# A vision block on 8 cores: loads, banks and the issue order of all five engines rearranged

**Profile.** One profiled execution on the slowest core, in us unless ns is written; L12 is line 12 of the kernel. 1 busy time (PEld: TensorE's weight loads), 2 busy tenths in 40 slices (PEclk: granted clock), 3 DMA queues, 4 the chain that ended last, 5 costly groups with the idle time before them and its releaser, 6 DMA issues.

```text
span 103.0 us, 1934 instructions; the slowest of 8 cores (101.2 to 103.0 us)
## 1 busy us (share of the span) xinstructions
PE 93.8 (91%) x605; PEld 78.8 (77%) x605; DVE 67.1 (65%) x162; ACT 65.3 (63%) x171; POOL 58.0 (56%) x77
## 2 busy tenths in 40 slices
PE   5988798999799999999969999999999997788974
PEld 5976687999799999999744667776765696567773
DVE  1020331000178999999899969999989998893970
ACT  4001133316799999999899999979319821656540
POOL 6304620000000499998939999979999993226600
PEclk9999999999999999999999999999999999999999
DMA  1989999999702500000893000000000000000011
GB/s 20 266 211 273 300 347 319 340 311 311 248 31 75 211 3 0 0 0 4 169 317 115 0 0 0 0 0 6 0 0 0 0 3 0 0 0 10 0 30 51
DMA packets 3276, 10.23 MB, mean 99 GB/s; under 512 B 417, under 2 KB 1233, under 8 KB 3138
## 3 DMA queue, kind: packets, MB, share of 16 engines
q1 hardware_dynamic: 3248, 10.07, 32.6%
q10 hardware_dynamic: 18, 0.03, 0.1%
HBM read 9.68 MB, written 0.44 MB: 98 GB/s over the span
## 4 chain that ended last, share of the span: by engine, by line
PE 69%; DVE 11%; DMA 9%; ACT 4%; issue 2%; SPq 1%; POOL 1%; DVEq 0%; ACTq 0%
PE ps L1088 16%; PE ps L1166 15%; PE ps L1198 13%; DMA xp<-x 9%; PE ps L1063 6%; PE ps L1100 5%; PE ps L1021 2%; PE ps L1038 2%; PE ps L1212 2%; DVE sm L988 2%; DVE rings L866 2%; PE ps L1111 1%; PE ps L1229 1%; PE ps L1145 1%; PE ps L1132 1%
## 5 line engine op out<-in xcount | busy, mean ns | idle before, releaser
L535 POOL TENSOR_TENSOR rings<-rings,Cs 128x408 f32<-128x408 f32 (+2 forms) x30 | 32.0, 1077 | 22.1 <-DVE rings L866 21.9
L866 DVE TENSOR_TENSOR_SCAN rings<-dec,ps 128x408 f32<-128x408 f32 (+2 forms) x30 | 30.7, 1051 | 1.2 <-PE ps L1166 0.4
L660 ACT ACTIVATE dec<-dlt,A 128x96 f32<-128x96 f32 (+1 forms) x96 | 28.9, 394 | 0.2 <-ACT cw L639 0.2
L1166 PE MATMUL ps<-rings,ident 128*128 128x255 f32 (+3 forms) x88 | 19.3, 369 | 0.2 <-ACT ps L671 0.2
L1166 PEld LDWEIGHTS ps<-rings,ident 128*128 128x128 f32 x88 | 15.4, 189 | 4.7 <-issue 1.3
L1088 PE MATMUL ps<-xinT,cw 128*128 128x128 f32 (+2 forms) x144 | 16.9, 277 | 0.4 <-ACT xinT L608 0.4
L1088 PEld LDWEIGHTS ps<-xinT,cw 128*128 128x128 f32 x144 | 16.5, 191 | 0.7 <-ACT xinT L608 0.7
L1198 PE MATMUL ps<-cw 85*128 85x425 f32 (+1 forms) x36 | 15.6, 547 | 1.0 <-DVE rings L866 1.0
L1021 PE MATMUL ps<-ones 128*128 128x128 f32 x90 | 13.5, 313 | 1.1 <-DVE ones L747 1.1
L1021 PEld LDWEIGHTS ps<-ones 128*128 128x128 f32 x90 | 13.1, 228 | 1.3 <-DVE ones L747 1.1
L1198 PEld LDWEIGHTS ps<-cw 85*128 85x128 f32 x36 | 6.4, 190 | 4.9 <-issue 4.5
(11 more groups left out here) (126 smaller groups left out, 118.3 us busy)
## 6 DMA issues: line engine op xcount, KB each, us to landing
cw<-conv_w SPq DMA_DIRECT2D x4, 576.0 KB, 13.9
Cs<-c_rows SPq DMA_DIRECT2D x2, 680.0 KB, 6.6
raw<-f_in SPq DMA_DIRECT2D x1, 1024.0 KB, 17.4
wdx<-w_dtx SPq DMA_DIRECT2D x1, 720.0 KB, 19.5
Cs<-c_rows SPq DMA_DIRECT2D x1, 612.0 KB, 4.9
wi<-w_in SPq DMA_DIRECT2D x1, 576.0 KB, 11.2
row<-rows SPq DMA_DIRECT2D x1, 544.0 KB, 20.5
head<-first SPq DMA_DIRECT2D x1, 525.5 KB, 7.6
```

Of the source, the lines that this page charges most:

```text
L535: product = pool.tensor_tensor(h, h, flat(Cs[t][:, s0:s0 + ns, :]), ALU.mult)
L660: last = act.activation(to, src, ACT.Exp, scale=A[:, c, s:s + 1])
L866: dve.tensor_tensor_scan(ring[k % RING][:, 0:n], flat(dec[g][:, c, TILES_OF[g].index(t), s0:s0 + ns, :]), w, 0.0, ALU.mult, ALU.add).then_ ...
L1166: last = pe.matmul(bank(b, nc_ * M[t], P, cs[0] * M[t]), ident[:], h[:, :, r * M[t]:(r + 1) * M[t]], start=False, stop=(end and r == left ...
```

**Old kernel.**

| | before |
|---|---|
| time, median of 3 runs | 104.74 us (104.55 to 106.54) |
| the profiled execution | 104.7 us; span of its slowest core 103.0 us, of the others 101.2 to 102.4 us |
| TensorE (PE) busy | 93.8 us (91%), granted clock 1.000 on every core |
| VectorE (DVE) busy | 67.1 us (65%) |
| ScalarE (ACT) busy | 65.3 us (63%) |
| GpSimd (POOL) busy | 58.0 us (56%) |
| chain that ended last | PE 69%, DVE 11%, DMA 9%, ACT 4% |

**Computes.**

```python
h = concat([cls_tok, patches @ conv_w + conv_b + pos])       # 128 images x 17 x 192
x_inner, z = split(layernorm(h) @ W_in)                        # 384 each
x_conv = silu(conv1d(x_inner, conv_w) + conv_b)                # 4 taps of 384 x 384
B, C = split(x_conv @ W_x)                                     # 16 states
delta = softplus(x_conv @ W_dt + b_dt)
h_t = exp(delta_t * A) * h_(t-1) + (delta_t * x_t) * B_t       # for each channel and state
y = (sum over states of h_t * C_t) + D * x_conv
h = h + layernorm2(y * silu(z) @ W_out)
# weight_quant: round(w / mean|w|) clipped to -1..1; activation_quant: 127 / max|x| of a row
g = bitlinear(layernorm(h), w_in); y = silu(gate) * up
h = h + bitlinear(y, w_out)
```

**Modification.**

- The second group's patches are loaded as two halves, `x10` and `x11`, and `emb(1)` runs as two halves too, each behind its own load. Tap 1 is loaded ahead of tap 2, and `dtx` (the weights of the step sizes, B and C) ahead of `raw1` (the feed-forward layer's).
- The first input product of group 0 (`xin`) and its copy (`x_inner`) go by thirds, each into a bank of its own. The convolution of group 0 runs tap by tap over all three output thirds, in three banks; its first product waits for each third of its input as it reads it.
- The sums of |w| (`weight_sums`) move from the early part of ScalarE's list to a place behind its last decays, `wsum` and `weight_scales` accordingly.
- States group (1, 1) is folded by pairs as well. Units 13, 25 and 27 are multiplied by C on VectorE instead of GpSimd.
- All four lists are new: among others `xin(1)` runs ahead of `bc(0)`, `root_x` ahead of `spread_d` on GpSimd, `gate(0)` and `up(0)` behind the last sums, and tile 1's `out_moments` and `out_normal`, and `first_scales(0)`, behind the last scan on VectorE.

```diff
-CONV = ([(0, 1), (0, 2), (0, 0), (1, 1), (1, 2), (1, 0), (0, 3), (1, 3), (2, 1), (2, 2), (2, 0), (2, 3)],
+CONV = ([(m, tap) for tap in (1, 2, 0, 3) for m in range(IC)],
...
-PAIRED = {(0, 1), (0, 3), (2, 0), (0, 0)}
+PAIRED = {(0, 0), (0, 1), (0, 3), (1, 1), (2, 0)}
...
-DVE_WEIGHED = set()
+DVE_WEIGHED = {13, 25, 27}
...
-SP_ORDER = ['in0', 'in1', 'x1', 'wi', 'tap2', 'tap1', 'tap0', 'tap3', 'raw1', 'dtx', 'raw2', 'wo', 'rows']
+SP_ORDER = ['in0', 'in1', 'x10', 'x11', 'wi', 'tap1', 'tap2', 'tap0', 'tap3', 'dtx', 'raw1', 'raw2', 'wo', 'rows']
...
 PE_BEFORE = {
-    0: [("warm", 12, 0, 7), ("emb", 0, 0, 0), ("warm", 2, 0, 7), ("emb", 0, 1, 0), ("emb", 1, 0, 5),
-        ("turnx", 0, 0, 4), ("turnx", 1, 0, 0), ("warm", 3, 0, 7), ("xin", 0, 0, 3), ("turnx", 2, 0, 6), ("conv", 0, 0, 3),
-        ("conv", 0, 1, 3), ("warm", 0, 0, 7), ("conv", 0, 2, 3), ("conv", 0, 3, 0), ("conv", 0, 4, 0),
-        ("conv", 0, 5, 0), ("conv", 0, 6, 3), ("w", 0, 0, 2)],
-    1: [("conv", 0, 7, 0), ("conv", 0, 8, 5), ("conv", 0, 9, 5), ("conv", 0, 10, 5), ("conv", 0, 11, 5),
-        ("warm", 0, 0, 1), ("dt", 0, 0, 3), ("bc", 0, 0, 1), ("xin", 1, 0, 5), ("dt", 0, 1, 3), ("warm", 0, 0, 7),
-        ("dt", 0, 2, 6), ("w", 1, 0, 2)],
-    2: [("dterm", 0, 0, 7), ("selB", 0, 0, 4), ("selC", 0, 0, 0), ("conv", 1, 0, 1), ("zero", 0, 0, 7),
-        ("zero", 0, 0, 7), ("conv", 1, 1, 1), ("conv", 1, 2, 1), ("conv", 1, 3, 1), ("w", 2, 0, 6)],
-    3: [("conv", 1, 4, 1), ("conv", 1, 5, 1), ("w", 3, 0, 5)],
-    4: [("zero", 0, 0, 7), ("conv", 1, 6, 1), ("w", 4, 0, 5)],
-    5: [("selB", 0, 1, 2), ("zero", 0, 0, 7), ("conv", 1, 7, 1), ("conv", 1, 8, 1), ("conv", 1, 9, 1),
-        ("conv", 1, 10, 1), ("conv", 1, 11, 1), ("w", 5, 0, 6)],
-    6: [("selB", 0, 2, 3), ("z", 0, 0, 4), ("z", 1, 0, 2), ("w", 6, 0, 5)],
-    7: [("wsum", 0, 0, 6), ("bc", 1, 0, 1), ("dt", 1, 0, 5), ("w", 7, 0, 4)],
-    8: [("selB", 0, 3, 3), ("w", 8, 0, 0)],
-    9: [("bT", 1, 0, 1), ("bT", 2, 0, 4), ("sum", 0, 0, 7), ("w", 9, 0, 0)],
-    10: [("sum", 1, 0, 7), ("sum", 2, 0, 7), ("turnu", 1, 0, 0), ("w", 10, 0, 1)],
-    11: [("turnu", 2, 0, 4), ("w", 11, 0, 1)],
-    12: [("w", 12, 0, 6)],
-    13: [("w", 13, 0, 2)],
-    14: [("w", 14, 0, 0)],
-    15: [("w", 15, 0, 3)],
-    16: [("w", 16, 0, 1)],
-    17: [("sum", 3, 0, 7), ("w", 17, 0, 4)],
-    18: [("w", 18, 0, 5)],
-    19: [("out", 0, 0, 2), ("w", 19, 0, 0)],
-    20: [("dterm", 1, 0, 7), ("w", 20, 0, 6)],
-    21: [("sum", 4, 0, 7), ("w", 21, 0, 3)],
-    22: [("w", 22, 0, 1)],
-    23: [("sum", 5, 0, 7), ("w", 23, 0, 2)],
-    24: [("w", 24, 0, 5)],
-    25: [("sum", 6, 0, 7), ("w", 25, 0, 1)],
-    26: [("turn1", 0, 0, 2), ("w", 26, 0, 4)],
-    27: [("zero", 1, 0, 7), ("out", 1, 0, 2), ("w", 27, 0, 6)],
-    28: [("dterm", 2, 0, 7), ("w", 28, 0, 5)],
-    29: [("sum", 7, 0, 7), ("w", 29, 0, 6)],
-    len(UNITS): [("gate", 0, 0, 4), ("up", 0, 0, 3), ("sum", 8, 0, 7), ("sum", 9, 0, 7), ("sum", 10, 0, 7),
-        ("out", 2, 0, 4), ("turn1", 1, 0, 3), ("turn2", 0, 0, 5), ("gate", 1, 0, 0), ("up", 1, 0, 6),
-        ("warm", 8, 0, 7), ("turn1", 2, 0, 2), ("gate", 2, 0, 3), ("up", 2, 0, 2), ("warm", 12, 0, 7),
-        ("ffn2", 0, 0, 5), ("turn2", 1, 0, 4), ("turn2", 2, 0, 2), ("turn2", 2, 1, 3), ("ffn2", 1, 0, 4),
-        ("ffn2", 2, 0, 0), ("warm", 8, 0, 7)],
+    0: [("warm", 12, 0, 7), ("emb", 0, 0, 3), ("warm", 2, 0, 7), ("emb", 0, 1, 3), ("emb", 1, 0, 5),
+        ("emb", 1, 1, 5), ("turnx", 0, 0, 2), ("turnx", 1, 0, 3), ("warm", 3, 0, 7), ("xin", 0, 0, 2),
+        ("xin", 0, 1, 5), ("xin", 0, 2, 1), ("conv", 0, 0, 0), ("conv", 0, 1, 6), ("conv", 0, 2, 4),
+        ("conv", 0, 3, 0), ("conv", 0, 4, 6), ("conv", 0, 5, 4), ("conv", 0, 6, 0), ("conv", 0, 7, 6),
+        ("conv", 0, 8, 4), ("conv", 0, 9, 0), ("conv", 0, 10, 6), ("conv", 0, 11, 4), ("turnx", 2, 0, 7),
+        ("dt", 0, 0, 3), ("dt", 0, 1, 4), ("dt", 0, 2, 6), ("xin", 1, 0, 7), ("bc", 0, 0, 1), ("w", 0, 0, 5)],
+    1: [("w", 1, 0, 1)],
+    2: [("conv", 1, 0, 3), ("conv", 1, 1, 3), ("selB", 0, 0, 4), ("selC", 0, 0, 0), ("w", 2, 0, 0)],
+    3: [("w", 3, 0, 4)],
+    4: [("w", 4, 0, 1)],
+    5: [("z", 0, 0, 7), ("selB", 0, 1, 6), ("selB", 0, 2, 2), ("conv", 1, 2, 3), ("conv", 1, 3, 3),
+        ("conv", 1, 4, 3), ("w", 5, 0, 0)],
+    6: [("conv", 1, 5, 3), ("conv", 1, 6, 3), ("conv", 1, 7, 3), ("w", 6, 0, 1)],
+    7: [("w", 7, 0, 4)],
+    8: [("conv", 1, 8, 3), ("conv", 1, 9, 3), ("conv", 1, 10, 3), ("conv", 1, 11, 3), ("z", 1, 0, 6),
+        ("dt", 1, 0, 3), ("selB", 0, 3, 6), ("bT", 1, 0, 1), ("bT", 2, 0, 0), ("bc", 1, 0, 4), ("w", 8, 0, 5)],
+    9: [("w", 9, 0, 2)],
+    10: [("dterm", 0, 0, 7), ("sum", 0, 0, 7), ("w", 10, 0, 1)],
+    11: [("sum", 1, 0, 7), ("turnu", 1, 0, 5), ("sum", 2, 0, 7), ("w", 11, 0, 5)],
+    12: [("w", 12, 0, 0)],
+    13: [("w", 13, 0, 4)],
+    14: [("w", 14, 0, 1)],
+    15: [("w", 15, 0, 5)],
+    16: [("w", 16, 0, 3)],
+    17: [("w", 17, 0, 0)],
+    18: [("sum", 3, 0, 7), ("w", 18, 0, 2)],
+    19: [("w", 19, 0, 4)],
+    20: [("out", 0, 0, 6), ("dterm", 1, 0, 7), ("turnu", 2, 0, 5), ("sum", 4, 0, 7), ("w", 20, 0, 3)],
+    21: [("w", 21, 0, 0)],
+    22: [("w", 22, 0, 5)],
+    23: [("w", 23, 0, 1)],
+    24: [("sum", 5, 0, 7), ("w", 24, 0, 3)],
+    25: [("w", 25, 0, 2)],
+    26: [("w", 26, 0, 0)],
+    27: [("sum", 6, 0, 7), ("w", 27, 0, 1)],
+    28: [("wsum", 0, 0, 4), ("dterm", 2, 0, 7), ("w", 28, 0, 5)],
+    29: [("w", 29, 0, 2)],
+    len(UNITS): [("out", 1, 0, 4), ("sum", 7, 0, 7), ("sum", 8, 0, 7), ("sum", 9, 0, 7), ("turn1", 0, 0, 2),
+        ("sum", 10, 0, 7), ("gate", 0, 0, 3), ("up", 0, 0, 2), ("out", 2, 0, 0), ("turn1", 1, 0, 1),
+        ("warm", 8, 0, 7), ("gate", 1, 0, 1), ("up", 1, 0, 5), ("turn1", 2, 0, 3), ("gate", 2, 0, 2),
+        ("up", 2, 0, 6), ("warm", 12, 0, 7), ("turn2", 0, 0, 2), ("turn2", 1, 0, 4), ("ffn2", 0, 0, 2),
+        ("turn2", 2, 0, 3), ("turn2", 2, 1, 6), ("ffn2", 1, 0, 5), ("ffn2", 2, 0, 3), ("warm", 8, 0, 7)],
 }
...
 DVE_BEFORE = {
     0: [("first_moments", 0), ("normalise", 0), ("first_moments", 1), ("normalise", 1), ("first_moments", 2),
-        ("normalise", 2), ("clamp_delta", 0, 0), ("make_delta", 0, 0), ("make_eye", 0), ("split_bc", 0),
-        ("clamp_delta", 0, 1), ("clamp_delta", 0, 2), ("make_delta", 0, 1), ("make_delta", 0, 2)],
-    8: [("split_bc", 1)],
-    9: [("clamp_delta", 1, 0)],
-    10: [("make_delta", 1, 0), ("weight_scales", 0)],
+        ("normalise", 2), ("make_eye", 0), ("clamp_delta", 0, 0), ("clamp_delta", 0, 1), ("clamp_delta", 0, 2),
+        ("make_delta", 0, 0), ("make_delta", 0, 1), ("make_delta", 0, 2), ("split_bc", 0)],
+    8: [("clamp_delta", 1, 0)],
+    9: [("split_bc", 1), ("make_delta", 1, 0)],
+    14: [("weigh_state", 13)],
     15: [("scan_out", 0)],
-    16: [("out_moments", 0)],
+    17: [("out_moments", 0)],
     18: [("out_normal", 0)],
-    21: [("first_scales", 0)],
-    24: [("scan_out", 1)],
-    26: [("out_moments", 1)],
-    29: [("out_normal", 1)],
-    len(UNITS): [("ffn_gate", 0), ("first_scales", 1), ("weigh", 0), ("scan_out", 2), ("ffn_amax", 0),
-        ("second_scales", 0), ("out_moments", 2), ("out_normal", 2), ("first_scales", 2), ("ffn_gate", 1),
-        ("ffn_gate", 2), ("ffn_amax", 1), ("second_scales", 1), ("ffn_amax", 2), ("second_scales", 2),
-        ("quantise_second", 2, 1), ("final", 0), ("keep_second", 2, 1), ("final", 1), ("final", 2)],
+    26: [("scan_out", 1), ("weigh_state", 25), ("weight_scales", 0)],
+    len(UNITS): [("weigh_state", 27), ("out_moments", 1), ("first_scales", 0), ("out_normal", 1), ("scan_out", 2),
+        ("first_scales", 1), ("ffn_gate", 0), ("out_moments", 2), ("out_normal", 2), ("first_scales", 2),
+        ("ffn_gate", 1), ("ffn_amax", 0), ("second_scales", 0), ("ffn_gate", 2), ("ffn_amax", 1),
+        ("second_scales", 1), ("ffn_amax", 2), ("second_scales", 2), ("quantise_second", 2, 1), ("final", 0),
+        ("keep_second", 2, 1), ("final", 1), ("final", 2)],
 }
...
 ACT_BEFORE = {
-    0: [("keep_embedding", 0), ("normal_T", 0), ("keep_embedding", 1), ("normal_T", 1), ("x_inner", 0),
-        ("conv_silu", 0, 0), ("conv_silu", 0, 1), ("weight_sums", 0), ("normal_T", 2), ("conv_silu", 0, 2),
-        ("softplus", 0, 0), ("weight_sums", 1)],
-    1: [("x_inner", 1), ("softplus", 0, 1), ("softplus", 0, 2), ("keep_c", 0, 0)],
-    3: [("weight_sums", 2)],
+    0: [("keep_embedding", 0), ("normal_T", 0), ("normal_T", 1), ("keep_embedding", 1), ("x_inner", 0, 0),
+        ("x_inner", 0, 1), ("x_inner", 0, 2), ("conv_silu", 0, 0), ("conv_silu", 0, 1), ("conv_silu", 0, 2),
+        ("normal_T", 2), ("softplus", 0, 0), ("softplus", 0, 1), ("softplus", 0, 2), ("x_inner", 1, 0)],
+    3: [("keep_c", 0, 0)],
     8: [("conv_silu", 1, 0), ("z_silu", 0), ("z_silu", 1)],
-    11: [("keep_b", 1), ("softplus", 1, 0)],
-    12: [("keep_b", 2)],
-    13: [("keep_uT", 1)],
-    14: [("keep_uT", 2)],
```

(71 more changed lines are left out.)

**Estimate beforehand.** The prediction took TensorE to bound the kernel from the second group's patches to the last sum. Its terms, 1.45 + 0.76 + 0.86 - 0.85 = 2.2 us, gave 102.5 us, range 101.0 to 104.2 us.

**After the run.** The kernel now needs 1.3% less time.

| | before | changed |
|---|---|---|
| time, median | 105.85 us over 20 runs beside the changed kernel's | 103.64 us over 20 runs |
| ratio | | 0.9866, 95% interval 0.9835 to 0.9898 |
| profiled execution | 104.7 us, span 103.0 us | 103.9 us, span 102.1 us |
| spans of the eight cores in it | 101.2 to 103.0 us, mean 101.85 | 98.8 to 102.1 us, mean 100.47 |
| granted TensorE clock | 1.000 on all eight | 0.983 on six, 1.000 on two |

The change is faster by 1.3%, where 2.1% was forecast (102.5 us against 104.74). In a second comparison, on the chip of the first experiments, the ratio was 0.9936 (0.9888 to 0.9984).

The account below looks back on a forecast made before the run.

Parts of the forecast that it names:

- the rest of the tail keeps its length: Tail: apart from the 0.85 us given back around VectorE's block for tile 1, its length was to stay unchanged.
- TensorE's list sets the time from the first loads to the last sum: From the second group's patches (11.25 us) to the last sum (86.06 us), TensorE was taken to bound the kernel.
- folding one more group of states by pairs: Scan stage: folding group (1, 1) takes away two of five identity matmuls of 0.379 us, gaining 0.76 us.
- tile 0's gate and up products behind the sums: Scan stage: moving these products from ahead of the last sums to behind them gains 0.86 us.
- 0.85 us are given back to VectorE's block for tile 1: Tail: tile 1's moments and normalisation now stand between VectorE's last scan and tile 2's output, costing 0.85 us.
- The start, 1.45 us: Start: load in halves and copy by thirds together gain 1.45 us; the convolution's work stays as it is.
- The halves of the patches' load: Start: three of six embedding products run before the second half of the load lands, gaining about 1.1 us.
- The thirds of the first product and its copy: Start: the 0.52 us copy is made by thirds behind the products, so perhaps 0.35 us of it vanishes.
- its taps, which the forecast took to land in time: Start: step weights and taps should land before they are needed in both orders, so their order gives little.

Follow-up runs that it names:

- the first experiments: Follow-up runs sharing one chip, beginning with the changed kernel run again without edit: 103.88 us against 104.65 for the kernel before, ratio 0.9936.

**Why the forecast gain came out too large.**

**Main cause.** The step that failed is that the rest of the tail keeps its length. The new order of TensorE's list has the 8 `warm` matmuls (work whose result nobody reads) ahead of tile 1's gate and up products instead of behind them. TensorE then stands idle for 1.55 us, and 0.49 us more shortly after, until tile 2's rows are quantised. On six of eight cores of the profile the granted clock falls from 1.00 to 0.50 around there, from 2.4 to 1.2 GHz. On the slowest core it is back by about 96 us, but the 12 `warm` matmuls in between, which stand ahead of the last transposes and products, take 4.47 us for 2.84. From the transpose of tile 2's rows to the end the changed kernel took 11.86 to 12.03 us on the six cores that fell and 10.46 and 10.62 us on the two that didn't; the kernel before took 10.79 us in the mean. With 6 more `warm` matmuls in the idle stretch none of 32 cores had a mean clock below 1, and the time was 101.48 us, ratio 0.974, where the changed kernel had 103.88 us, ratio 0.994, beside it. With the 8 `warm` matmuls taken from that place of the kernel before, all 32 cores fell, and its time rose from 104.65 to 106.15 us, ratio 1.018, though nothing was added. The Trainium skill, in "TensorE: Matmul & The Clock Gate", Part 1, has the same two clocks, the lower one for an array that has been idle; the 0.50 between 93 and 95 us on the slowest core of the changed kernel agrees.

**That TensorE's list sets the time from the first loads to the last sum.** This held only in part. In the changed kernel the chain that ended last leaves TensorE at 48 us and runs mostly over GpSimd from 51 to 81 us; GpSimd has 26% of the chain, where it had 1% before. The last sum did come earlier by more than was summed: it ended 68.34 us after the first convolution product before and 66.12 us after the change, 2.2 us less, where 1.62 were summed (0.76 for folding one more group of states by pairs, 0.86 for tile 0's gate and up products behind the sums). Without the folding the sums ended 0.5 us later, so that term was somewhat too large. If the gate and up products brought their 0.86 us, which no run shows alone, another 0.8 us came from the new orders, by parts that no run separates.

**That 0.85 us are given back to VectorE's block for tile 1.** Right, and by the mechanism named: the output product of tile 2 started 0.61 us behind the last sum before and 1.56 us behind it in the changed kernel, 0.95 us given back. In that block VectorE also waits 0.28 us for GpSimd's addition, which was not foreseen. Which engine sets the whole stage stays open, as both tests of it came out level. With or without the folding, the output product came 67.7 us after the first convolution product. Without it VectorE waited 0.73 us for the sums of tile 1, but its next product with C took 0.80 us instead of 1.65 us and ended at the same time, 58.03 us after the first convolution product on core 1. With all products with C on GpSimd, VectorE waited 2.5 us for GpSimd's addition, and the stretch was 67.8 us.

**The start, 1.45 us.** The sum was right and its parts were not, which is luck. From the first group's second load to the first convolution product it took 8.50 us before and 7.06 us after. The halves of the patches' load, priced at 1.1 us, are worth 0.4 to 0.5 us: the stretch that they shorten went from 2.04 to 1.68 us in the mean, and with one load again it was 2.17 us where two gave 1.65. The price was read from one core, the slowest, where that load came last; on four of the eight cores it was there in time. The thirds of the first product and its copy were priced at 0.35 us, but the stretch from the first product to the first of the convolution lost 0.88 us (2.35 to 1.47). Two things in it were not in the sum. A transpose of 0.38 us has moved from ahead of the convolution into a wait behind it, and on three of the cores before the convolution had also waited for its taps, which the forecast took to land in time. The wait for the copy, 0.42 us on the slowest core, is gone as a whole. The last 0.20 us lie ahead of the first product, and no run separates them. Of these 1.44 us, 0.37 us don't show in this profile, since the first group's second load was used that much later on the cores in the mean (8.57 us for 8.20). That isn't the change's doing: in a second profile of the changed kernel it was 7.96 us, and 8.12 us in that with the idle stretch filled.

**The sum.** Start 1.44 and stretch 1.27, less 0.37 for the load and 0.16 ahead of the transpose, is 2.2 us in the mean over the cores, the size that was forecast. That it agrees is partly luck, for the stretch had been given 0.77 us (0.76 and 0.86 less 0.85). From the transpose to the end the profile then loses 0.8 us (11.59 for 10.79). The fall of the clock costs 1.05 us of the mean, against the 10.54 us of the two cores that kept theirs, and 1.4 us on a core that falls. The slowest core, which sets the time, was one of these in each of the 30 runs of the changed kernel. With the idle stretch filled the whole forecast gain is there and a little more (ratio 0.974).

**What to carry to other kernels.**

A filler matmul has a place as well as a number: when an order is changed, list the idle stretches of TensorE in the new order and put the fillers into the longest, ahead of anything that stands on the path. Read the clock core by core and not as one mean; 0.983 over 102 us was about 1.4 us lost on the path. And price a wait for a load over all cores, since the slowest core of one profile can be the one whose load came late.

**What the runs showed of the hardware.**

- In this kernel's tail the clock fell behind short idle stretches of TensorE. The changed kernel has idle stretches of 1.55 and 0.49 us there, and a mean clock below 1 on 45 of 80 cores (and 97 of 160 in the first 20 runs). The kernel before without its 8 `warm` matmuls has 1.94 and 0.71 us (0.55 on three cores), and it was 32 of 32. With 0.15 and 0.71 us, in the kernel before, it was 3 of 104, and with 0.22 and 0.49 us, in the changed kernel with 6 more `warm` matmuls, none of 32. The idle stretches are those of one profiled run each. The same list thus ran at either clock, from one core of an execution to the next.
- A product of two SBUF tiles on VectorE took 1.64 us at 510 and at 425 elements a partition, and 0.78 us for 425 elements another time. GpSimd was at work on its own products each time. On core 1 of the changed kernel:

```profile
73.31 1.64 DVE L875 TENSOR_TENSOR rings<-rings,Cs 128x425 f32<-128x425 f32 x1
...
78.97 0.78 DVE L875 TENSOR_TENSOR rings<-rings,Cs 128x425 f32<-128x425 f32 x1
```

  GpSimd took 1.26 us for the same 510 elements, so that the move cost VectorE more than it relieved GpSimd of. With one group of states less folded by pairs, the first of these two products began 0.85 us later in the order of work on core 1 (57.23 us after the first convolution product instead of 56.38) and ended at the same 58.03 us, with GpSimd's product beside it unmoved at 56.31 us. On all eight cores it took 0.80 to 0.83 us there, and 1.63 to 1.67 us with the folding. The Trainium skill, in "SBUF — State Buffer", section "SBUF: two separate sides", has a port pair that a VectorE operation with two SBUF inputs and a GpSimd operation that reads SBUF hold in turn, each for the whole instruction. Equal times for unequal sizes, and an end that stays where it is when the start moves, agree with a wait inside the instruction; no run here took GpSimd's work away to show it.
